# A layer kernel with a new order of its steps, and four matrix products a body whose result nobody reads

## The chip, the cores and the metric

The kernel runs on one core of a Trainium2 chip. A core has five engines that matter here: TensorE (PE in the profile, with its weight loads as PEld), VectorE (DVE), ScalarE (ACT), GpSimd (POOL) and SyncE (SP), which only starts DMA transfers. They run at the same time, each in the order of its own queue of instructions, and wait for each other by semaphores. The time is device microseconds (us) of one execution, the median of three.

## The reference, cut to what matters

The input is x, 32 sequences of 256 tokens with 128 features. The output is `x + attention(xn) + ffn(xn)` with `xn = layernorm(x)`.

The attention is a gated delta rule with 12 heads, keys of 64 and values of 128:

```python
q = silu(conv(xn @ Wq)); k = silu(conv(xn @ Wk)); v = silu(conv(xn @ Wv))   # causal, 4 taps a channel
gk = -exp(A_log) * softplus(xn @ Wgk + dt_bias); beta = sigmoid(xn @ Wb + b_b)
q, k = l2norm(q) * scale, l2norm(k)
def step(S, (qt, kt, vt, bt, gt)):
    S = S * exp(gt)
    delta = (vt - kt @ S) * bt
    S = S + outer(kt, delta)
    return S, qt @ S
o = o * rsqrt(mean(o * o) + 1e-5) * g_norm_weight
o = o * g * sigmoid(g)          # g = xn @ Wg
out = o @ Wo
```

The feed-forward part quantises its input, its weights and its hidden layer in blocks of 16 to a 4-bit grid, and computes `(silu(gate) * up) @ w_down` with 352 hidden features.

## The kernel before, in words

A sequence of 256 tokens is two tiles of 128. Within a tile the recurrence is not run token by token. The kernel forms the 128x128 matrices of key-key and query-key products with their decays, inverts the triangular one (in blocks of 32), and carries the state S from the first tile to the second. All tensors are f32, and each f32 product is two MATMUL rows in the trace.

The work of one sequence is cut into some 270 **steps**, and the table `ORDER` (line 30) lists them once. A step is `(name, index, offset)`. Body `it` of the unrolled loop, for `it` from -2 to 31, executes every step for sequence `it + offset`. So a body finishes one sequence (offset 0: the block inversion's last products MY, MZ, MX, the recurrence SE and SO, the gate and output products GP, OT, WO), does the first part of the next (offset 1: the projections QK and VP, their convolutions, the norms, the matrices GR, the lanes) and normalises the one after (offset 2: LN, LN2, XN). Every engine walks the same table and executes its own share of each step, in the table's order. Nothing else decides the order.

Names used below; a name with `r` at its end is the step in which ScalarE or VectorE reads what the product of that name left in PSUM:

- QK 0 to 5 (line 1126) and VP 0 to 5 (line 1159) project keys with queries, and values, two heads at a time. QKr and VPr (lines 648, 670) are ScalarE's first tap. **QKt and VPt** (line 863) are VectorE's other three taps, six instructions each. QKs and VPs are the SiLU.
- QT (line 1135) transposes keys and queries, QTr (659) squares them, QN (928) sums the squares. SSr, CJ turn the sums into factors.
- ZB, ZBr, ZBe, ZBg, GC: the decay and beta values. GC (line 1112) needs ZBg. DDg (POOL, line 545), DD (PE, 1118) and DDr (ACT, 642): the decay matrices.
- GR 0 to 5 (PE, lines 1143 and 1144) and GRr 0 to 11 (DVE, line 958): the matrices.
- LOUT, LLOAD, LANEP 0 to 7 (POOL, lines 558 to 571), STORE, TSTORE, FETCH, TFETCH (SP): the 32x32 diagonal blocks go to DRAM, come back one block to a partition, are inverted by GpSimd, and go back. MY, MZ, MY2, MX, MZ2 put the blocks of the inverse together. MY 0 waits for TFETCH, MZ 0 for FETCH.
- SE 3 to 18 and SO 5 to 18: the recurrence, a pipeline over the heads. A step SE is up to four products into bank BE (lines 1254, 1261, 1266, 1270), read by ScalarE (lines 727 to 736). A step SO is up to three into bank BO (1284, 1290), read by VectorE (1003, 1005, 1009). The third product of SE n needs line 1003 of SO n-1.
- SQ, OS, OG: the output's norm and gate. KT, KTr: transposed keys. FU, FUm, HQ, HT, YO: the feed-forward part. XQ0 0 and 1, XQ: the input's quantisation (VectorE, in two parts) and its transpose.
- LN: statistics of the sequence after next (VectorE, lines 879 to 881). XR: the load of x for the residual. YOr (line 1033): the last addition.

The products other than SE and SO take one of six PSUM banks in turn (`ring_plan`, line 97, goes through the table and hands out the banks). A step that takes a bank waits until the reader of its last content is done: in the kernel before, QK 3 takes the bank that VPt 0 gives back, and QT 2 the one that DDr 0 gives back.

Of the kernel before, what the change touches and what calls it, by code (L numbers as in the profile page):

```python
# [29 lines left out]
ORDER = (  # L30
    ("QK", 0, 1), ("ZB", 0, 1), ("ZBr", 0, 1), ("VT", 2, 0), ("QK", 1, 1), ("LANEP", 6, 0), ("QKr", 0, 1),
    ("QKt", 0, 1), ("VPs", 5, 0), ("VP", 0, 1), ("LANEP", 7, 0), ("ZBe", 0, 1), ("VPr", 0, 1), ("ZBg", 0, 1),
    ("VPt", 0, 1), ("DDg", 0, 1), ("VT", 5, 0), ("QKr", 1, 1), ("QKt", 1, 1), ("QK", 2, 1), ("GC", 0, 1),
    ("VTr", 2, 0), ("GCr", 0, 1), ("QKr", 2, 1), ("QKt", 2, 1), ("STORE", 0, 0), ("TSTORE", 0, 0), ("QKs", 0, 1),
    ("FETCH", 0, 0), ("TFETCH", 0, 0), ("VTr", 5, 0), ("QK", 3, 1), ("DDg", 1, 1), ("QT", 0, 1), ("QKs", 1, 1),
    ("VT", 3, 0), ("QKr", 3, 1), ("QTr", 0, 1), ("QKt", 3, 1), ("QK", 4, 1), ("QKr", 4, 1), ("QN", 0, 1),
    ("QKs", 2, 1), ("DDg", 2, 1), ("VTr", 3, 0), ("QKt", 4, 1), ("QT", 1, 1), ("VP", 1, 1), ("QTr", 1, 1),
    ("QK", 5, 1), ("DD", 0, 1), ("QKs", 3, 1), ("QKr", 5, 1), ("DD", 1, 1), ("VPr", 1, 1), ("DDr", 0, 1),
    ("DDr", 1, 1), ("VT", 4, 0), ("DD", 2, 1), ("DDg", 3, 1), ("QT", 2, 1), ("DDr", 2, 1), ("QTr", 2, 1),
    ("VP", 2, 1), ("VTr", 4, 0), ("VPr", 2, 1), ("DD", 3, 1), ("QN", 1, 1), ("QT", 3, 1), ("DDr", 3, 1),  # L40
    ("MY", 0, 0), ("VPt", 1, 1), ("MY", 1, 0), ("MYr", 0, 0), ("MZ", 0, 0), ("SSr", 0, 1), ("QKt", 5, 1),
    ("GR", 0, 1), ("CJ", 0, 1), ("QTr", 3, 1), ("MYr", 1, 0), ("MZr", 0, 0), ("GR", 1, 1), ("VPt", 2, 1),
    ("GRr", 0, 1), ("GRr", 1, 1), ("QKs", 4, 1), ("MZ", 1, 0), ("GRr", 2, 1), ("DDg", 4, 1), ("MZr", 1, 0),
# [1300 lines left out]
```

How the kernel before makes its waits and increments, by code:

```python
        @block.sync  # L405
# [5 lines left out]
                sp.dma_start(wzb[:, 0:NH], Wgk).then_inc(s_wload, 16)  # L411
                sp.dma_start(wzb[:, NH:2 * NH], Wb).then_inc(s_wload, 16)
                for n, c in enumerate((conv_k, conv_q)):
                    sp.dma_start(ckq[:, n, :, :], c.rearrange("(p c) t -> c p t", c=P)).then_inc(s_wload, 16)
                sp.dma_start(zbias[:, 0:NH], dt_bias.partition_broadcast(P)).then_inc(s_wload, 16)
                sp.dma_start(zbias[:, NH:2 * NH], b_b.partition_broadcast(P)).then_inc(s_wload, 16)
                sp.dma_start(negA[:, :], A_log.partition_broadcast(P)).then_inc(s_wload, 16)
                sp.dma_start(wv[:, :], Wv).then_inc(s_wval, 16)
                sp.dma_start(cvv[:, :, :], conv_v.rearrange("(h c) t -> c h t", c=P)).then_inc(s_wval, 16)
                sp.wait_ge(s_setp, 1)
                hsf = hs[:, :, :].rearrange("p t i -> p (t i)")
                for n, w in enumerate((w_gate, w_up)):
                    dst = wraw[:, 3 * n:3 * n + 3, :]
# [7 lines left out]
            def iteration(it):  # L432
                for kind, a, i in of(it):
                    if kind == "LN" and not zero(i):
                        sp.wait_ge(s_xn, i)
                        sp.dma_start(xin[:, :, :], x_v[i]).then_inc(s_x, 16)
                    if kind == "XR":
                        if not zero(i):
                            sp.wait_ge(s_yr, i)
                        sp.dma_start(xres[:, :, :], x_v[i]).then_inc(s_xres, 16)
                    if kind == "YOr":
```

## Time and profile before

| | |
|---|---|
| median of 3 runs | 2799.27 us (2799.01 to 2800.21) |
| the profiled execution | 2799.01 us, span 2797.3 us |
| PE busy, share | 2573.2 us, 92% |
| DVE busy | 2424.2 us, 87% |
| ACT busy | 2274.7 us, 81% |
| POOL busy | 1611.4 us, 58% |
| mean granted TensorE clock | 0.949 |
| chain that ended last | PE 75%, DVE 13%, ACT 8%, issue 2%, POOL 1% |

The span goes from the first to the last instruction; the profiled execution took 1.7 us more than it. A busy time is the time in which an engine had an instruction in work. The chain is followed back from the last instruction, at each step to what released it. The granted clock is a share of full speed: 1.00 is 2.4 GHz, 0.50 is 1.2 GHz.

### The profile page before, as it was taken

To read this page: it belongs to the slowest core of one execution; us is meant where nothing else is said; L and a number is where in the kernel's file an instruction comes from. 1 tells how busy PE (TensorE), PEld (TensorE's weight loads), DVE (VectorE), ACT (ScalarE), POOL (GpSimd) and SP (SyncE) were. 2 spreads that over 40 slices of the span, in tenths; PEclk is the share of its full clock that TensorE was granted. 3 is DMA by queue.
4 is the path that set the end of the run, shared out by engine and by line. 5 is a ranking of instruction groups with operands and counts; after the bars stand their busy time and mean duration, and the time that the engine had idled before them with its cause. 6 is when DMAs were issued, how large, how long until landed. Compare 5 with 4: busy or idle time off the path is not lost.

```text
span 2797.3 us, 73430 instructions
## 1 busy us (share of the span) xinstructions
PE 2573.2 (92%) x25423; PEld 2096.6 (75%) x25423; DVE 2424.2 (87%) x6817; ACT 2274.7 (81%) x7010; POOL 1611.4 (58%) x2418
## 2 busy tenths in 40 slices
PE   5799999999999999999999999999999999999987
PEld 3577877778777778777778777778777778777776
DVE  7888889888989888999888989888989888899872
ACT  4588888888888888888888888888888888888874
POOL 3565555665555665556665556665556665556660
PEclk8799999999999999999999999999999999999997
DMA  2110111110111111121111111111111101211101
GB/s 69 23 38 17 37 38 39 25 38 17 37 38 31 33 35 19 37 39 27 37 29 25 37 39 25 38 24 29 38 38 25 38 21 33 38 38 25 36 17 25
DMA packets 319326, 90.28 MB, mean 32 GB/s; under 512 B 283057, under 2 KB 310001, under 8 KB 318961
## 3 DMA queue, kind: packets, MB, share of 16 engines
q1 hardware_dynamic: 318960, 85.59, 15.6%
q8 instruction: 207, 3.39, 0.5%
q14 instruction: 159, 1.29, 0.2%
HBM read 46.76 MB, written 38.80 MB: 31 GB/s over the span
## 4 chain that ended last, share of the span: by engine, by line
PE 75%; DVE 13%; ACT 8%; issue 2%; POOL 1%; DMA 0%; SPq 0%; DVEq 0%; ACTq 0%; POOLq 0%
PE bank_o L1284 6%; DVE KQ L863 6%; PE ring L1314 6%; PE ring L1176 6%; PE ring L1143 6%; PE bank_e L1254 4%; PE ring L1159 4%; PE ring L1135 4%; PE bank_e L1266 3%; DVE vc L863 3%; PE bank_e L1261 3%; PE bank_e L1270 3%; PE bank_o L1290 3%; PE ring L1297 3%; PE ring L1126 3%; PE ring L1118 3%
## 5 line engine op out<-in xcount | busy, mean ns | idle before, releaser
L566 POOL TENSOR_TENSOR laneA<-laneA,laneT 96x30 f32<-96x30 f32 (+14 forms) x960 | 497.0, 518 | 75.3
L563 POOL TENSOR_TENSOR laneT<-laneA 96x30 f32<-96x30 f32 (+14 forms) x960 | 490.6, 511 | 68.0
L863 DVE SCALAR_TENSOR_TENSOR vc<-ring,cvv,vc 128x255 f32<-128x255 f32 (+2 forms) x1152 | 465.5, 473 | 13.3 <-ACT vc L670 10.0
L863 DVE SCALAR_TENSOR_TENSOR KQ<-ring,ckq,KQ 128x255 f32<-128x255 f32 (+2 forms) x1152 | 459.6, 472 | 4.7
L551 POOL TENSOR_TENSOR sqk<-sse,phalf 128x8 f32<-128x8 f32 x96 | 157.4, 1640 | 344.8 <-DVE sse L933 344.8
L958 DVE SCALAR_TENSOR_TENSOR UP<-ring,cj,gm 128x256 f32<-128x256 f32 x768 | 317.2, 476 | 14.0 <-PE ring L1143 11.7
L1126 PE MATMUL ring<-xnT,wqk 128*128 128x256 f32 x768 | 250.4, 458 | 85.8 <-DVE vc L863 85.3
L545 POOL TENSOR_TENSOR gm<-g,mle 128x512 f32<-128x512 f32 x192 | 200.9, 1068 | 187.6 <-DVE UP L958 177.2
L1003 DVE SCALAR_TENSOR_TENSOR V<-bank_o,eG,V 128x128 f32<-128x128 f32 x384 | 134.1, 349 | 184.5 <-PE bank_o L1290 131.1
L762 ACT ACTIVATE junk<-V 128x128 f32<-128x128 f32 x768 | 232.5, 311 | 55.7 <-ACT V L736 40.6
L576 POOL TENSOR_TENSOR rO<-ov,mhalf 128x8 f32<-128x8 f32 x96 | 177.5, 1849 | 137.7 <-DVE ov L1014 137.6
L1126 PEld LDWEIGHTS ring<-xnT,wqk 128*128 128x128 f32 x768 | 162.4, 231 | 108.5 <-DVE vc L863 88.6
L1284 PE MATMUL bank_o<-Sb,KQ 128*128 128x128 f32 x1536 | 239.6, 279 | 1.1 <-DVE V L1009 1.0
L1025 DVE SCALAR_TENSOR_TENSOR V<-V,rO,ring 128x128 f32<-128x128 f32 x768 | 214.3, 340 | 23.5 <-POOL rO L576 22.5
L648 ACT ACTIVATE KQ<-ring,ckq 128x256 f32<-128x256 f32 x384 | 164.2, 491 | 82.8 <-PE ring L1126 82.8
L687 ACT ACTIVATE V<-ring,sqk 128x128 f32<-128x128 f32 x768 | 219.8, 385 | 0.0
L727 ACT ACTIVATE eps<-bank_e 128x128 f32<-128x128 f32 x384 | 104.4, 272 | 135.7 <-PE bank_e L1270 55.3
L1284 PEld LDWEIGHTS bank_o<-Sb,KQ 128*128 128x128 f32 x1536 | 202.2, 192 | 14.2 <-DVE V L1009 12.1
L1159 PE MATMUL ring<-xnT,wv 128*128 128x256 f32 x768 | 206.8, 393 | 1.9 <-DVE vc L863 1.9
L1314 PEld LDWEIGHTS ring<-wo,otb 128*128 128x128 f32 x1536 | 188.9, 192 | 17.0 <-issue 15.3
L1118 PE MATMUL ring<-gm,mgt 128*128 128x512 f32 x384 | 197.7, 596 | 2.0 <-DVE UP L958 1.8
L1254 PEld LDWEIGHTS bank_e<-V,UP 128*128 128x128 f32 x768 | 125.5, 190 | 97.1 <-ACT V L736 40.0
(159 smaller groups left out, 7758.9 us busy)
## 6 DMA issues: line engine op xcount, KB each, us to landing
to_lanes<-UP SPq DMA_DIRECT2D x128, 96.0 KB, 2.8
laneA<-to_lanes SPq DMA_DIRECT2D x32, 384.0 KB, 3.5
from_lanes<-laneA SPq DMA_DIRECT2D x32, 384.0 KB, 3.0
UP<-from_lanes SPq DMA_DIRECT2D x128, 96.0 KB, 3.2
turned_lanes<-laneX SPq DMA_DIRECT2D x32, 288.0 KB
N<-turned_lanes SPq DMA_DIRECT2D x96, 96.0 KB, 3.4
xin<-_attn_hidden_states_dram SPq DMA_DIRECT2D x32, 128.0 KB, 3.2
xres<-_attn_hidden_states_dram SPq DMA_DIRECT2D x32, 128.0 KB, 3.4
```

The source lines that it names most:

```text
L563: link(nc.gpsimd.tensor_tensor(t, A[:, 0:m, j:j + 1].broadcast_to([LANES, m, n]), A[:, j:j + 1, j + 1:BLK].broadcast_to([LANES, m, n]), AL ...
L566: link(nc.gpsimd.tensor_tensor(w, w, t, ALU.add))
L687: ins = nc.scalar.activation(values(t, h), b[:, n * P:(n + 1) * P], ACT.Copy, scale=sqk[:, t * NH + h:t * NH + h + 1])
L762: ins = nc.scalar.activation(junk[:, t, :], values(t, h), ACT.Square, accum_out=ssO[:, t, h:h + 1])
L863: ins = nc.vector.scalar_tensor_tensor(acc[:, n, s:T], src[:, n * T:n * T + T - s], wt(n)[:, TAPS - 1 - s:TAPS - s], acc[:, n, s:T], ALU.m ...
L958: ins = nc.vector.scalar_tensor_tensor(UP[:, par(), NT * a + t, :, :], b[:, t * 2 * P:(t + 1) * 2 * P].rearrange("p (k n) -> p k n", k=2), ...
L1118: mm(b[:, :], mgt[:, :], decay(a).rearrange("p h t n -> p (h t n)"), start=True, stop=False)
L1126: ins = mm(b[:, w * T:(w + 1) * T], wqk[:, w, a * P:(a + 1) * P], xnT[:, par(), :], start=True, stop=True)
L1159: ins = mm(b[:, n * T:(n + 1) * T], wv[:, h * P:(h + 1) * P], xnT[:, par(), :], start=True, stop=True)
L1254: ins = mm(BE[:, 0:P], tri(NT * h), values(0, h), start=True, stop=True)
L1284: ins = mm(BO[:, w * P:(w + 1) * P], KQ[:, h // 2, w, P:2 * P], Sb[:, h % 2, :], start=True, stop=True)
L1314: ins = mm(y[:, t * P:(t + 1) * P], otb[:, a % 2, n, :], wo[:, h, :], start=False, stop=(a == 5 and n == 3))
```

## The change

It has two parts. The table `ORDER` is written anew: the same steps in another order (some with another offset, so that they are done one body earlier or later in the table, for the same sequence). And four steps named KW are added to it, with a branch for TensorE alone:

```diff
+KEEP = ((("CJ", 2, 1), ("KTr", 0, 1)), (("CJ", 2, 1), ("OS", 0, 1)), (("KW", 0, 0), ("SO", 5, 0)), ...
 ORDER = (
-    ("QK", 0, 1), ("ZB", 0, 1), ("ZBr", 0, 1), ("VT", 2, 0), ("QK", 1, 1), ("LANEP", 6, 0), ("QKr", 0, 1),
...
+    ("QK", 0, 1), ("VPs", 5, 0), ("ZB", 0, 1), ("QKr", 0, 1), ("ZBr", 0, 1), ("QKt", 0, 1), ("QK", 1, 1),
...
+                    if kind == "KW":
+
+                        if not zero(i):
+                            pe.wait_ge(s_or, cnt(i, len(O_SLOTS), 0))
+                        mm(BO[:, :], ident[:, :], wv[:, 0:4 * P], start=True, stop=True)
```

`KEEP` is read nowhere in the file. A KW step is one 128x128 by 128x512 product in f32 of the identity and the value weights into bank BO. It signals nothing, and SO 5 overwrites what it leaves. All four stand before SO 5 and have offset 0.

The steps of which the text below speaks stand as follows. TensorE, the start of a body (1126 and 1150 are QK, 1106 and 1130 ZB, 1167 and 1191 VT, 1159 and 1183 VP, 1112 and 1136 GC, 1135 and 1159 QT; the changed file's lines are 24 higher, from the KW branch on 29). Before:

```order
L1126 MATMUL ring<-xnT,wqk 128x256 x2
L1106 MATMUL ring<-wzb,xnT 128x24 x2
L1167 MATMUL ring<-ident,vc 128x128 x4
L1126 MATMUL ring<-xnT,wqk 128x256 x2
L1159 MATMUL ring<-xnT,wv 128x256 x2
L1167 MATMUL ring<-ident,vc 128x128 x4
L1126 MATMUL ring<-xnT,wqk 128x256 x2
L1112 MATMUL ring<-g,mle 128x24
L1113 MATMUL ring<-g,mgt 128x24
L1126 MATMUL ring<-xnT,wqk 128x256 x2
L1135 MATMUL ring<-ident,KQ 128x128 x4
```

TensorE, the same place in the changed kernel:

```order
L1150 MATMUL ring<-xnT,wqk 128x256 x4
L1136 MATMUL ring<-g,mle 128x24
L1137 MATMUL ring<-g,mgt 128x24
L1191 MATMUL ring<-ident,vc 128x128 x4
L1320 MATMUL bank_o<-wv,ident 128x512
L1183 MATMUL ring<-xnT,wv 128x256 x4
L1159 MATMUL ring<-ident,KQ 128x128 x4
L1191 MATMUL ring<-ident,vc 128x128 x4
L1320 MATMUL bank_o<-wv,ident 128x512
```

The first rows left out there are QK 0, ZB, QK 1 and a VT. QK 3 now stands ahead of GC and in the bank of another reader, two VP stand together, and a KW (line 1320) fills the row after two of the VT.

VectorE, from the matrices to the first steps of the recurrence (958 is GRr, 1003 with 1005 an SO step, 805 to 808 the second part of XQ0). Before:

```order
L958 SCALAR_TENSOR_TENSOR UP<-ring,cj,gm 128x256 x8
L1003 SCALAR_TENSOR_TENSOR V<-bank_o,eG,V 128x128
L1005 TENSOR_SCALAR qse<-bank_o,eG 128x128
L805 TENSOR_TENSOR qv<-qv,qc 128x256
L806 TENSOR_TENSOR qv<-qv,qc 128x256
L808 TENSOR_TENSOR xq<-qv,qs 128x256
```

The same place in the changed kernel:

```order
L982 SCALAR_TENSOR_TENSOR UP<-ring,cj,gm 128x256 x8
L829 TENSOR_TENSOR qv<-qv,qc 128x256
L830 TENSOR_TENSOR qv<-qv,qc 128x256
L832 TENSOR_TENSOR xq<-qv,qs 128x256
L1027 SCALAR_TENSOR_TENSOR V<-bank_o,eG,V 128x128
L1029 TENSOR_SCALAR qse<-bank_o,eG 128x128
```

The three instructions of XQ0 1 have moved from behind SO 6 to ahead of it. The statistics of LN, which stood between SO 7 and SO 8 before, have moved further up on VectorE, into the middle of GRr:

```order
L952 TENSOR_REDUCE ssr<-sq 128x4x2
L903 BN_STATS stats<-xin 128x6
L904 BN_AGGR mv<-stats 128x2
L903 BN_STATS stats<-xin 128x6
L904 BN_AGGR mv<-stats 128x2
L905 TENSOR_SCALAR veps<-mv 128x2
L982 SCALAR_TENSOR_TENSOR UP<-ring,cj,gm 128x256 x2
```

There they follow QN 5 and stand ahead of GRr 4.

## Rows read from the trace of the kernel before

**Rows 1.** The page: the span, and the granted clock in 40 slices.
```profile
span 2797.3 us, 73430 instructions
...
PEclk8799999999999999999999999999999999999997
```

**Rows 2.** Stretches: stretch, length, busy (instructions) of five engines, clock, DMA, GB/s.
```profile
1200.04:1284.12 84.08, 79.38 (x796) 64.73 (x795) 75.02 (x212) 70.98 (x220) 50.11 (x76) 0.96 0.17 32
1200.04:1242.88 42.84, 38.14 (x488) 28.62 (x487) 41.06 (x109) 36.65 (x88) 21.68 (x30) 0.92 0.22 40
...
1204.35:1221.00 16.65, 12.92 (x51) 8.86 (x52) 16.49 (x43) 14.49 (x37) 11.10 (x19) 0.79 0.51 92
1243.92:1282.70 38.78, 38.78 (x295) 33.83 (x293) 32.33 (x99) 33.01 (x131) 27.16 (x44) 1.00 0.11 23
```

**Rows 3.** Waits of PE: total us, times, longest.
```profile
PE ring L1126 <- DVE vc L863: 85.3, 32, 3.3
PE ring L1112 <- DVEq L906: 25.7, 31, 0.8
```

**Rows 4.** PE in order of time: start, us, instruction, [idle before it, releaser].
```profile
1207.58 2.07 PE L1126 MATMUL ring<-xnT,wqk 128*128 128x256 f32 x4 [2.64 <-DVE vc L863]
...
1215.22 1.02 PE L1118 MATMUL ring<-gm,mgt 128*128 128x512 f32 x2
1216.08 0.38 PE L1119 MATMUL ring<-negm,identb 128*128 128x512 bf16 x1
...
1220.08 0.66 PE L1135 MATMUL ring<-ident,KQ 128*128 128x128 f32 x4 [0.82 <-ACT gm L642]
```

**Rows 5.** ACT in order of time, same columns.
```profile
1218.14 1.28 ACT L642 ACT_TABLE_LOAD   x1
1219.43 1.57 ACT L642 ACTIVATE gm<-ring 128x512 f32<-128x512 f32 x3
...
1228.69 0.38 ACT L707 ACTIVATE N<-ring 32x256 f32<-32x256 f32 x1
1229.08 0.76 ACT L709 ACTIVATE UP<-ring 32x256 f32<-32x256 f32 x2
```

**Rows 6.** DVE in order of time, same columns.
```profile
1200.04 0.21 DVE L894 TENSOR_TENSOR z<-ring,zbias 128x48 f32<-128x48 f32 x1 [0.80 <-PE ring L1106]
...
1226.16 2.44 DVE L958 SCALAR_TENSOR_TENSOR UP<-ring,cj,gm 128x256 f32<-128x256 f32 x6 [0.38 <-PE ring L1143]
...
1242.88 0.35 DVE L1003 SCALAR_TENSOR_TENSOR V<-bank_o,eG,V 128x128 f32<-128x128 f32 x1 [0.20 <-PE bank_o L1284]
...
1243.41 0.41 DVE L805 TENSOR_TENSOR qv<-qv,qc 128x256 f32<-128x256 f32 x1
...
1244.32 0.42 DVE L808 TENSOR_TENSOR xq<-qv,qs 128x256 f32<-128x256 f32 x1
...
1246.03 0.29 DVE L879 BATCH_NORM_STATS2 stats<-xin 128x6 f32<-128x128 f32 x1
...
1247.11 0.17 DVE L881 TENSOR_SCALAR veps<-mv 128x2 f32<-128x2 f32 x1
```

**Rows 7.** PE in order of time in the recurrence and at the body's end.
```profile
1243.92 0.39 PE L1266 MATMUL bank_e<-V,UP 128*128 128x128 f32 x2
...
1245.64 0.49 PE L1254 MATMUL bank_e<-V,UP 128*128 128x128 f32 x2
1245.96 0.39 PE L1261 MATMUL bank_e<-eps,Kt 128*128 128x128 f32 x2
...
1282.70 1.03 PE L1126 MATMUL ring<-xnT,wqk 128*128 128x256 f32 x4
```

**Rows 8.** GpSimd's decay factors, and two groups of DMA issues on SP's queue.
```profile
1212.20 4.09 POOL L545 TENSOR_TENSOR gm<-g,mle 128x512 f32<-128x512 f32 x4
...
1213.16 2.25 SPq L486 DMA_DIRECT2D UP<-from_lanes  x4
1215.50 1.61 SPq L481 DMA_DIRECT2D N<-turned_lanes  x3
```

More of the change, by code:

```diff
@@ L25 @@
 TURNED = 3
+KEEP = ((("CJ", 2, 1), ("KTr", 0, 1)), (("CJ", 2, 1), ("OS", 0, 1)), (("KW", 0, 0), ("SO", 5, 0)), (("KW", 1, 0), ("SO", 5, 0)), (("KW", 2, 0), ("SO", 5, 0)), (("KW", 3, 0), ("SO", 5, 0)), (("ZBr", 0, 1), ("XQ0", 0, 1)), (("ZB", 0, 1), ("QK", 2, 1)), (("ZBr", 0, 1), ("QKt", 2, 1)), (("QK", 2, 1), ("FU", 0, 1)), (("GPr", 0, 0), ("OG", 0, 0)), (("GPr", 1, 0), ("OG", 1, 0)), (("GPr", 2, 0), ("OG", 2, 0)), (("GPr", 3, 0), ("OG", 3, 0)), (("GPr", 4, 0), ("OG", 4, 0)), (("GPr", 5, 0), ("OG", 5, 0)))
 WEIGHTS_AT = ("FU", 0)
@@ L30 @@
 ORDER = (
-    ("QK", 0, 1), ("ZB", 0, 1), ("ZBr", 0, 1), ("VT", 2, 0), ("QK", 1, 1), ("LANEP", 6, 0), ("QKr", 0, 1),
[L32 to L40, printed above, removed]
@@ L41 @@
-    ("MY", 0, 0), ("VPt", 1, 1), ("MY", 1, 0), ("MYr", 0, 0), ("MZ", 0, 0), ("SSr", 0, 1), ("QKt", 5, 1),
-    ("GR", 0, 1), ("CJ", 0, 1), ("QTr", 3, 1), ("MYr", 1, 0), ("MZr", 0, 0), ("GR", 1, 1), ("VPt", 2, 1),
-    ("GRr", 0, 1), ("GRr", 1, 1), ("QKs", 4, 1), ("MZ", 1, 0), ("GRr", 2, 1), ("DDg", 4, 1), ("MZr", 1, 0),
[3 rows of a table removed]
-    ("MY2r", 1, 0), ("GRr", 4, 1), ("GR", 3, 1), ("SE", 3, 0), ("GRr", 5, 1), ("GRr", 6, 1), ("SSr", 2, 1),
[20 rows of a table removed]
-    ("LANEP", 4, 1), ("OTr", 4, 0), ("HT", 1, 1), ("WO", 4, 0), ("LANEP", 5, 1), ("OTr", 5, 0), ("WO", 5, 0),
@@ L69 @@
-    ("KTr", 1, 1), ("HTr", 0, 1), ("HTr", 1, 1), ("VPt", 5, 1), ("YOr", 0, 0), ("VPs", 4, 1),
+    ("QK", 0, 1), ("VPs", 5, 0), ("ZB", 0, 1), ("QKr", 0, 1), ("ZBr", 0, 1), ("QKt", 0, 1), ("QK", 1, 1),
+    ("ZBe", 0, 1), ("VT", 3, 0), ("VTr", 3, 0), ("QKr", 1, 1), ("QK", 2, 1), ("QK", 3, 1), ("QKr", 2, 1),
+    ("ZBg", 0, 1), ("GC", 0, 1), ("DDg", 0, 1), ("VT", 2, 0), ("QKt", 1, 1), ("KW", 0, 0), ("GCr", 0, 1),
+    ("DDg", 1, 1), ("QKr", 3, 1), ("QKs", 0, 1), ("VP", 0, 1), ("VP", 1, 1), ("QKt", 2, 1), ("QT", 0, 1),
@@ new lines @@
+    ("VTr", 2, 0), ("VT", 5, 0), ("KW", 1, 0), ("QKs", 1, 1), ("QT", 1, 1), ("VPr", 0, 1), ("QTr", 0, 1),
+    ("VPr", 1, 1), ("VP", 2, 1), ("QKt", 3, 1), ("QTr", 1, 1), ("TSTORE", 0, 0), ("DDg", 2, 1), ("VT", 4, 0),
+    ("VTr", 5, 0), ("VPr", 2, 1), ("QK", 4, 1), ("QKs", 2, 1), ("VPt", 1, 1), ("DD", 0, 1), ("KW", 2, 0),
+    ("KW", 3, 0), ("VPt", 2, 1), ("TFETCH", 0, 0), ("QT", 2, 1), ("QKr", 4, 1), ("DD", 1, 1), ("QKs", 3, 1),
+    ("DDr", 0, 1), ("DD", 2, 1), ("QTr", 2, 1), ("MY", 0, 0), ("DDr", 1, 1), ("VTr", 4, 0), ("QN", 0, 1),
@@ new lines @@
+    ("MY", 1, 0), ("DDg", 3, 1), ("MY", 2, 0), ("VPt", 0, 1), ("MYr", 0, 0), ("QK", 5, 1), ("QN", 1, 1),
+    ("DDr", 2, 1), ("FETCH", 0, 0), ("QN", 2, 1), ("MZ", 0, 0), ("QKr", 5, 1), ("QT", 3, 1), ("QKt", 4, 1),
+    ("SSr", 0, 1), ("DD", 3, 1), ("MZr", 0, 0), ("MY2", 0, 0), ("QKt", 5, 1), ("QTr", 3, 1), ("GR", 0, 1),
+    ("MYr", 1, 0), ("DDr", 3, 1), ("QKs", 4, 1), ("CJ", 0, 1), ("VPs", 0, 1), ("QN", 3, 1), ("GRr", 0, 1),
+    ("QKs", 5, 1), ("GRr", 1, 1), ("GR", 1, 1), ("GRr", 2, 1), ("MZ", 1, 0), ("QT", 4, 1), ("DDg", 4, 1),
@@ new lines @@
+    ("MY2r", 0, 0), ("SSr", 1, 1), ("GRr", 3, 1), ("GR", 2, 1), ("DDg", 5, 1), ("MZr", 1, 0), ("QT", 5, 1),
[4 rows of a table added]
+    ("CJ", 2, 1), ("GRr", 8, 1), ("VPs", 1, 1), ("GR", 5, 1), ("GRr", 9, 1), ("MX", 2, 0), ("GRr", 10, 1),
+    ("GRr", 11, 1), ("XQ0", 1, 1), ("MZ2r", 1, 0), ("SE", 6, 0), ("SO", 6, 0), ("VP", 3, 1), ("VPr", 3, 1),
+    ("SE", 7, 0), ("SO", 7, 0), ("XQ", 0, 1), ("MY2r", 2, 0), ("XQr", 0, 1), ("SE", 8, 0), ("SO", 8, 0),
+    ("FU", 0, 1), ("LOUT", 0, 1), ("SQ", 8, 0), ("FUr", 0, 1), ("SE", 9, 0), ("LLOAD", 0, 1), ("FUm", 0, 1),
[14 rows of a table added]
@@ L70 @@
+    ("OTr", 3, 0), ("VPr", 5, 1), ("OT", 5, 0), ("STORE", 0, 1), ("OTr", 4, 0), ("WO", 3, 0), ("VPs", 4, 1),
+    ("WO", 4, 0), ("HQ", 3, 1), ("OTr", 5, 0), ("HT", 0, 1), ("VPt", 5, 1), ("HT", 1, 1), ("HTr", 0, 1),
+    ("WO", 5, 0), ("HTr", 1, 1), ("YOr", 0, 0),
 )
```

41 rows, old and new, of the table ORDER are left out of this document.

## The prediction

> **What bounds the kernel now.** I read the page first: the granted clock is at full speed in hardly a slice, so TensorE loses some of it again and again, not in one place [rows 1]. The stretches come next. From one ZB to the next a body takes 84.08 us; in it PE is busy 79.38 us, DVE 75.02 and ACT 70.98 [rows 2]. No single engine bounds the body, so I cut it in two. In the first 42.84 us DVE is busy 41.06 and PE 38.14. From 1243.92 to 1282.70 PE is busy all the 38.78 us at clock 1.00, and DVE 32.33 [rows 2]. The front half is VectorE's, the back half TensorE's. PE's waits say the same: QK waits for VPt 32 times, 85.3 us in all, and GC for the decay values 31 times, 25.7 us [rows 3]; behind SO 7 there is no wait of PE worth a row.
>
> In time order: QK 3 waits 2.64 us for VPt 0, to get its bank back. Then the clock has dropped: four matmul rows of QK take 2.07 us there and 1.03 us at the body's end, so that is 1.2 against 2.4 GHz. At 1220.08 PE waits once more, 0.82 us, for ScalarE's DDr 0 (bank of QT 2) [rows 4, 7], which stands behind a table load of 1.28 us [rows 5]. In the 16.65 us from 1204.35 to 1221.00 PE is busy 12.92 us at a mean clock of 0.79, DVE 16.49 us [rows 2].
>
> **The change, part by part.** I put t = 0 where QK 0 starts: one body before 1282.70, at 1198.62 [rows 7, 2].
>
> *The four KW.* One is an f32 product over 512 columns, as DD's first; DD's second product starts 0.86 us behind the start of that [rows 4]. So 4 x 0.86 = 3.44 us of PE time a body. They stand in the front, where PE has 42.84 - 38.14 = 4.7 us free, and about 2.5 us more in the slow stretch (some 5 us of matmuls there would take half) [rows 2, 4]. I take nothing for them: PE's spare time in VectorE's half hides them. If that cover were gone they would cost all of 3.44 us. They wait for nothing late (BO's last reader is SO 18 of the body before), and in the front nobody waits for bank BO before SO 5.
>
> *The clock.* QK 3 no longer waits for VPt 0: VPt 0 now stands behind VPt 2, and PE has KW 0 and 1, two VP and two VT to do. The longest wait left at the start is GC's, about 1.2 us, since less is queued ahead of it. I expect the clock to stay up. What is that worth? Between 1207.58 and the table load PE and ACT were on the path, so up to 2.5 us get free at 1220. But DVE has no idle time to give back there: up to SO 6 it waits 0.38 us for GR 0 and 0.20 us for SO 6 [rows 6]. The gain in VectorE's half is at most these 0.6 us.
>
> The Trainium skill ("TensorE: Matmul & The Clock Gate", section on oscillation in real kernels) counts the extra wall time of a cold stretch as its length times one minus the ratio of the clocks. Here that would make the whole 2.5 us a body a gain, against the 0.6 us that DVE's rows allow; it is a rival below.
>
> *VectorE's half.* What DVE has to do from ZBr to GRr 11 is the same set of steps as before: six QKt, VPt 0 to 2, six QN, twelve GRr, SO 5, the first half of XQ0. VPt's place among them shifts no work out of the half. Two pieces come in. LN lasts from 1246.03 to 1247.28, 1.25 us, and now stands ahead of GRr 4. XQ0 1 lasts from 1243.41 to 1244.74, 1.33 us, and now stands ahead of SO 6 [rows 6]. Of waits, the 0.38 us before GRr 0 mostly stays (GR 0 takes the bank of QKt 5, the DVE step shortly ahead of it: I keep 0.2), and the 0.20 us goes. One is new: QN 4 needs QTr 4. QT 4 takes the bank of GRr 1 instead of having a free one, and on ScalarE QTr 4 stands behind MY2r 0 and MZr 1, whose three copies take 0.38 + 0.76 us [rows 5]. DVE gets there early, since QN 4 now comes right behind GRr 3. That is between 0 and 1.1 us (the three copies all exposed); I take 0.7, as the queue ahead is full. SO 6 started its first instruction at 1242.88, and gave its result at 1243.23, t = 44.6 [rows 6]. Now: 44.6 + 1.25 + 1.33 + 0.7 - 0.4 = 47.5; some tenths less, as decay values and sums at the front no longer alternate with late ones (0 to 0.9; I take 0.8, from DVE's idle links in its 42.84 us, of which 1.8 us were not busy). So t = 46.7.
>
> *The hand-over.* SE 7's third product needs that result. It ran at 1243.92, t = 45.3, 0.7 us behind it [rows 6, 7]. Now it starts at 46.7: 1.4 us later. The bounds: 45.8 with no wait on DVE at all, 47.5 with every term.
>
> *TensorE's half.* Behind that product the same products remain in both orders (FU, GP, OT, WO, VT 0 and 1, two KT, XQ, MZ2, YO, HT, VP 4 and 5, SE and SO to 18): 38.78 us. So DVE's relief from LN there buys nothing. The small waits inside can change. The start of SE 8 takes 0.32 us for two rows that take 0.22 elsewhere [rows 7], and there are some eight of that kind, 0.9 us. At best they all go. At worst new ones come: SE 13, SO 13 and SE 14 now follow with no product between, so that ScalarE's four reads and two squares stand between them (0.5 us), the same at SE 16 (0.5), and SO 11 comes behind VPt 3 and SO 10 on DVE (0.5); against the 0.9 that is 0.6 more in all. I take zero.
>
> *GpSimd and the queue of SP.* LANEP 6 and 7 and STORE are in the table one body earlier, but in GpSimd's own order they follow LANEP 5 as before. The decay factors start at 1212.20, t = 13.6, the first ready a microsecond later [rows 8]; DD 0 comes to PE at about t = 15, so POOL does not stop it. On SP, TFETCH and FETCH change places. FETCH's four issues (2.25 us) were first and TFETCH's three (1.61 us) second [rows 8]. Now MY 0 may start a little earlier and FETCH is issued at about t = 18, and lands at about 23; MZ 0 is behind QK 5, which waits for VPt 0 until t = 21 and then comes to 23.5. That fits with half a microsecond in hand, and it costs nothing while DVE bounds that half. The new place of XR makes SP wait for the end of the body, ten microseconds ahead of the STORE behind it: nothing.
>
> **The sum.** A body: KW 0, clock at most inside the DVE terms, VectorE's half +1.4, TensorE's half 0: 84.08 + 1.4 = 85.5 us. There are 31 bodies with both a finishing and a beginning sequence: 31 x 1.4 = 43 us. The first two and the last bodies are chains of waits on which the order hardly acts; nothing for them. The profiled execution took 2799.0 us for a span of 2797.3, within 0.3 us of the median. So 2799 + 43 = 2842 us.
>
> **Rivals.**
> 1. *The recurrence stalls too.* VectorE's half as above, and the 0.6 us of waits in TensorE's half on top: 2.0 us a body, 2799 + 62 = 2861 us. For it: back-to-back SE and SO. Against it: the table's other distances are like those before.
> 2. *Faster: PE's small waits in the back half go.* VectorE's half without any wait ends at t = 45.8, 0.5 us later for PE, and the 0.9 us of small waits vanish, because YO, GP and the VT stand where they fill them. Then 0.4 us less a body, 2799 - 12 = 2787 us. It decides from the point where the third product of SE 7 comes earlier than t = 46.2. For it: VectorE's steps ahead of PE's banks (QKt first) feed PE earlier. Against it: 1.25 + 1.33 us of added DVE work in a half where DVE is busy 41.06 of 42.84 us.
> 3. *The slow clock is on the path in full.* 31 x 2.5 = 78 us less: 2721 us. For it: PE and ACT hand on to each other from 1207 to 1220. Against it: DVE's full row beside it [rows 2]. This is what the Trainium skill's sum for cold time would give.
> 4. *The KW are not hidden,* because PE becomes the bound in the front as well: 31 x 3.44 = 107 more, 2906 us. Against it: 4.7 us of idle time.
> 5. *It comes out even:* the added DVE work costs what the small waits give back, 2794 to 2805 us.
>
> **How the numbers follow.** The forecast 0.44, rival 1 0.18, rival 4 0.05, rival 2 0.15, rival 3 0.05, rival 5 0.13. A measurement here tells 0.2%, 6 us, from no change. So faster 0.20, same 0.13, slower 0.67. The range goes from 2780 (rival 2, with a little more) to 2868 (rival 1, with a tenth a body more); rivals 3 and 4 are outside, with a tenth of the chance. The likeliest case alone would be 2820 to 2860.
>
> **What would show it.** In the new profile: the clock above 0.97 in the mean and no stretch of a body at half speed (right: the KW and the new order hold it); four rows at bank_o<-wv a body, of 0.86 us each from start to start, with PE waits left around them; DVE busy for 44 us or more of the stretch from ZBr to SO 6, and PE waiting for line 1003's successor ahead of the third product of SE 7 (right: the hand-over is later). If PE has no wait there and SE 7's third product runs before t = 45.5, the DVE terms were wrong, and the time is below 2799. If PE is busy throughout the front, rival 4 holds. If waits of half a microsecond stand before SE 14 and SE 16, it is rival 1.

## The result, and the profile after

The changed kernel takes 2867.9 us (median of 4, 2865.6 to 2872.0), the kernel before beside it 2799.1 us (2793.9 to 2800.2): 1.0251 times as long, 95% interval 1.0233 to 1.0269. That is 69 us more, where 43 were forecast, and at the very top of the range (2780 to 2868). The page of the profiled execution has these rows, to be laid beside [rows 1] and the table of before:

```profile
span 2871.5 us, 73819 instructions
...
PE 2652.8 (92%) x25679; PEld 2086.6 (73%) x25679; DVE 2419.4 (84%) x6817; ACT 2289.1 (80%) x7010; POOL 1634.4 (57%) x2418
...
PEclk8899999999999999999999999999999999999997
...
PE 45%; DVE 27%; POOL 13%; issue 6%; DMA 4%; ACT 3%; SPq 2%; DVEq 0%; POOLq 0%; ACTq 0%
```

The mean clock rose from 0.949 to 0.984; the row of digits can't tell, since a 9 is anything from 90%. PE's share of the chain of waits fell from 75% to 45%. VectorE, GpSimd and the transfers came into it: work that had lain beside the chain now is part of it.

I read one body from the start of its QK 0 (1230.36) to that of the next (1316.38): 86.02 us, against 84.08. The stretches, with columns as in [rows 2]:

```profile
1231.78:1275.98 44.20, 41.21 (x502) 29.02 (x501) 42.41 (x117) 39.18 (x91) 21.85 (x30) 1.00 0.21 44
1276.38:1316.38 40.00, 39.16 (x292) 34.16 (x293) 31.56 (x93) 31.16 (x127) 27.85 (x44) 1.00 0.09 18
```

The first runs from ZBr to SO 6 (42.84 us before), the second from the third product of SE 7 to QK 0 (38.78 us before, with PE busy in all of it; now PE is idle in 0.84 us). Both halves are longer, not only VectorE's. PE in order of time in this body:

```profile
1236.50 1.02 PE L1320 MATMUL bank_o<-wv,ident 128*128 128x512 f32 x2
1238.82 1.13 PE L1183 MATMUL ring<-xnT,wv 128*128 128x256 f32 x4 [0.43 <-DVE KQ L887]
...
1276.38 0.49 PE L1290 MATMUL bank_e<-V,UP 128*128 128x128 f32 x2 [1.01 <-DVE V L1027]
...
1278.20 0.49 PE L1278 MATMUL bank_e<-V,UP 128*128 128x128 f32 x2 [0.22 <-ACT V L760]
...
1286.78 0.71 PE L1308 MATMUL bank_o<-Sb,KQ 128*128 128x128 f32 x4 [0.18 <-DVE V L1033]
...
1294.33 0.49 PE L1278 MATMUL bank_e<-V,UP 128*128 128x128 f32 x2 [0.44 <-ACT V L760]
```

Line 1320 is a KW, with waits of PE behind it. Line 1290 is the third product of SE 7, late by VectorE at t = 46.02 (t as in the prediction). The last three rows are the starts of SE 8, SO 11 and SE 14: small waits in the half that had none worth a row. VectorE in this body, from QN 4 to SO 6:

```profile
1262.22 0.69 DVE L952 TENSOR_REDUCE ssr<-sq 128x8 f32<-128x512 f32 x1 [0.36 <-ACT sq L683]
...
1263.91 0.28 DVE L903 BATCH_NORM_STATS2 stats<-xin 128x6 f32<-128x128 f32 x1
...
1265.07 0.88 DVE L982 SCALAR_TENSOR_TENSOR UP<-ring,cj,gm 128x256 f32<-128x256 f32 x2
...
1274.73 0.41 DVE L829 TENSOR_TENSOR qv<-qv,qc 128x256 f32<-128x256 f32 x1
...
1275.98 0.34 DVE L1027 SCALAR_TENSOR_TENSOR V<-bank_o,eG,V 128x128 f32<-128x128 f32 x1
```

QN 4 waits for ScalarE, LN takes 1.16 us to the next instruction's start and XQ0 1 takes 1.25, and the last row is the result that the hand-over needs, 0.2 us of waiting gone from in front of it [rows 6]. The waits of PE over the whole span (total, times, longest):

```profile
PE bank_e L1290 <- DVE V L1027: 30.9, 32, 1.0
PE bank_e L1278 <- ACT V L760: 22.2, 68, 0.4
```

This body is one of the shorter ones of the execution. ZBr's first instruction, with its durations and its first and last start, before and then after:

```profile
L894 DVE TENSOR_TENSOR z<-ring,zbias x32: 206/208/209, 14.8 to 2632.2; 128x48 f32<-128x48 f32 x32
```

```profile
L918 DVE TENSOR_TENSOR z<-ring,zbias x32: 207/208/209, 14.8 to 2703.5; 128x48 f32<-128x48 f32 x32
```

The 31 intervals between are 84.4 us in the mean before and 86.7 after, 2.3 us more; 31 x 2.3 = 71 us of the 74 us that the two spans are apart, so nearly all of the loss lies in the bodies. After, they go from 86.0 to 87.8 us, and once to 90.9. Behind the third product of SE 7 a body of the changed kernel takes 40.0 us, whether it is short or long (more by over 0.1 in two of 30 bodies, at most 40.6); what differs lies ahead of it. In 16 of the 30 bodies from QK 0 to QK 0 the chain goes through transfers (they take 87.0 us in the mean, the other 14 take 86.4), in the kernel before in none. It does in the next body (86.3 us; start, us, what):

```profile
1327.51 2.02 POOL laneX L595
1329.55 2.99 DMA turned_lanes<-laneX
1333.48 1.11 SPq L505
1334.64 0.53 SPq L510
...
1336.35 3.37 DMA UP<-from_lanes
...
1339.86 0.18 PE ring L1239
```

GpSimd's last lane step, TSTORE's transfer, TFETCH's issues (line 505), FETCH's (line 510) and its landing stand one behind the other, and MZ 0 (line 1239) starts on PE when it has landed. The prediction costed them at nothing. PE's waits for them over the span:

```profile
PE ring L1229 <- DMA N<-turned_lanes: 19.2, 8, 14.7
PE ring L1239 <- DMA UP<-from_lanes: 4.9, 12, 1.1
```

Of the first (MY 0, for TFETCH) 14.7 us are the last body's; the kernel before has such a wait there alone, 18.8 us. That leaves 9.4 us, 0.3 a body.

### The profile page after: what moved, and what is told of

Its sections match the earlier page's. It is cut to its first block, busy times and chain, and to the rows that moved or that the text cites. A ratio compares the mean times of both kernels' runs of the same rounds, so it can differ in the third digit from the quotient of the medians.

```text
span 2871.5 us, 73819 instructions
## 1 busy us (share of the span) xinstructions
PE 2652.8 (92%) x25679; PEld 2086.6 (73%) x25679; DVE 2419.4 (84%) x6817; ACT 2289.1 (80%) x7010; POOL 1634.4 (57%) x2418
## 4 chain that ended last, share of the span: by engine, by line
PE 45%; DVE 27%; POOL 13%; issue 6%; DMA 4%; ACT 3%; SPq 2%; DVEq 0%; POOLq 0%; ACTq 0%
DVE UP L982 7%; POOL laneT L587 5%; POOL laneA L590 5%; DVE vc L887 5%; DVE KQ L887 5%; PE bank_o L1308 4%; PE ring L1142 4%; PE ring L1200 4%; PE bank_e L1278 3%; PE ring L1167 3%; PE ring L1343 3%; PE bank_e L1290 3%; PE bank_e L1294 2%; PE bank_e L1285 2%; PE ring L1108 2%
## 5 line engine op out<-in xcount | busy, mean ns | idle before, releaser
L590 POOL TENSOR_TENSOR laneA<-laneA,laneT 96x30 f32<-96x30 f32 (+14 forms) x960 | 513.1, 534 | 75.2
L587 POOL TENSOR_TENSOR laneT<-laneA 96x30 f32<-96x30 f32 (+14 forms) x960 | 516.9, 538 | 68.0
L600 POOL TENSOR_TENSOR rO<-ov,mhalf 128x8 f32<-128x8 f32 x96 | 166.4, 1733 | 155.9 <-DVE ov L1038 155.4
L1167 PE MATMUL ring<-KQ 64*128 64x256 f32 x768 | 211.6, 405 | 9.9 <-issue 3.5
L1168 PE MATMUL ring<-KQ 64*128 64x256 f32 x768 | 212.7, 406 | 0.0
L694 ACT ACTIVATE vc<-ring,cvv 128x256 f32<-128x256 f32 x384 | 163.9, 490 | 52.5 <-PE ring L1183 52.5
```

Of the source, the lines that this page charges most:

```text
L587: link(nc.gpsimd.tensor_tensor(t, A[:, 0:m, j:j + 1].broadcast_to([LANES, m, n]), A[:, j:j + 1, j + 1:BLK].broadcast_to([LANES, m, n]), AL ...
L590: link(nc.gpsimd.tensor_tensor(w, w, t, ALU.add))
L1167: e_done = mm(even[:, o], KQ[krows(0), a, 0, ts], KQ[krows(0), a, :, ts], start=True, stop=True)
L1168: o_done = mm(odd[:, o], KQ[krows(1), a, 0, ts], KQ[krows(1), a, :, ts], start=True, stop=True)
```

## The experiments

Lines are each kernel's own: where a kernel was made from the changed one, they are 24 higher than in before. Each was timed beside the kernel before, whose median lay between 2797.5 and 2799.2 us.

**No KW (e1).** All four KW removed, the rest as changed.

```diff
-("KW", 0, 0), ("KW", 1, 0), ("KW", 2, 0), ("KW", 3, 0)
```

> The changed kernel without its four KW steps, all else the same. Theory H (VectorE bounds the front, the KW lie in TensorE's spare time there): no gain from taking them out, 0 us; if the clock falls again in the waits that are left, up to 0.5 us a body slower, so 2868 to 2883 us. Rival K (the KW are on the path, since TensorE is late in the front too): 31 x 3.44 = 107 us less at most, 2761; a quarter of that, 2841, would still show that one of the four is on the path.

2864.9 us (2862.0 to 2865.1), ratio 1.0234 [1.0218, 1.0249], clock 0.983. Without them the time is 3 us less, which the two intervals do not tell apart, and not 107. PE waits elsewhere instead:

```profile
PE ring L1142 <- DVE vc L887: 49.0, 32, 1.7
PE ring L1183 <- DVE KQ L887: 40.6, 32, 2.4
```

Line 1142 is DD: PE comes to it up to 1.7 us early and waits for VectorE. So the KW are hidden, and the clock stays up by the new order alone.

**The KW in the old order (e2).** What is the clock worth by itself?

```diff
 ("GC", 0, 1)
+("KW", 0, 0), ("KW", 1, 0), ("KW", 2, 0)
...
 ("DD", 2, 1)
+("KW", 3, 0)
```

> The kernel before, with the KW branch and four KW steps added, three between GC and QK 3, where PE waits 2.64 us for VPt 0, and one behind DD 2, ahead of the 0.82 us wait of QT 2. The order is otherwise that of before. Theory H: the clock stays up, TensorE and ScalarE are earlier, but VectorE has only 0.58 us of waits to give back in the front: 0 to 0.6 us a body less, 2780 to 2799 us. The rule of the clock gate in full: 2.5 us a body less, 2721 us. Rival K: 31 x 3.44 more where the steps do not fit into the waits, up to 2906 us.

2783.4 us (2781.8 to 2784.4), ratio 0.9944 [0.9929, 0.9959], clock 0.986. It beats both kernels, by 16 us against before: 0.5 us a body, net of what the KW themselves may cost there. That is inside the 0.6 us which VectorE's waits allowed, and far from 2.5.

```profile
PE ring L1135 <- DVE KQ L863: 49.4, 63, 1.2
PE ring L1112 <- DVEq L906: 25.2, 31, 1.3
```

The 85.3 us that QK waited for VPt [rows 3] became 3.3; 49.4 us of waits for the same engine stand at QT. In the mean of its bodies the stretch from ZBr to SO 6 went from 43.07 us (VectorE busy 41.07) to 42.57 (40.97), all of it at clock 1.00. VectorE still sets the half.

**The two pieces on VectorE taken back (e3, e4, e5).** In the changed kernel, XQ0 1 goes behind SO 6 (e3), LN behind SO 7 (e4), both (e5).

```diff
-("XQ0", 1, 1)
...
 ("SO", 6, 0)
+("XQ0", 1, 1)
```

```diff
-("LN", 0, 2)
...
 ("SO", 7, 0)
+("LN", 0, 2)
```

> The changed kernel with XQ0 1 (1.25 us of VectorE) moved back behind SO 6, as it was before the change. Theory H: the third product of SE 7 waits 1.01 us for SO 6 now; SO 6 comes 1.25 us earlier, so the wait goes: 1.0 us a body, 31 us, 2837 us. Rival C (the recurrence and ScalarE set the back half anyway, and take the time back at SE 8, SO 11 and SE 14): under 0.3 us a body, 2859 or more.

> The changed kernel with LN (1.16 us of VectorE) moved back behind SO 7, as it was before the change. Theory H: SO 6 comes 1.16 us earlier and the wait of 1.01 us goes: 1.0 us a body, 31 us, 2837 us; behind SO 7 VectorE waits 1.28 and 1.47 us for TensorE, so LN is hidden there. Rival C: under 0.3 us a body, 2859 or more.

> The changed kernel with both XQ0 1 behind SO 6 and LN behind SO 7, the two places of before. With XQ0 1 alone the wait of the third product of SE 7 for SO 6 was gone (2830.6 us). Theory H as first stated (VectorE's work ahead of SO 6 counts only until that wait is gone): the second move brings nothing more, 2827 to 2833 us. Rival D (VectorE sets the whole front, and its banks and results release TensorE before SO 6 too): up to 1.16 us a body more, 2795 to 2815 us.

e3: 2830.6 us (ratio 1.0116 [1.0099, 1.0133]), 37 less. e4: 2840.2 (1.0150 [1.0135, 1.0165]), 28 less. e5: 2826.8 (1.0101 [1.0086, 1.0116]), 41 less. The two gains don't add: after the first the hand-over is no longer late. In e5 the third product of SE 7 (line 1290), at t = 44.66, has no wait in front:

```profile
1251.53 0.39 PE L1285 MATMUL bank_e<-eps,Kt 128*128 128x128 f32 x2
1251.75 0.39 PE L1290 MATMUL bank_e<-V,UP 128*128 128x128 f32 x2
```

Its body begins at 1207.09 and the next at 1291.66, so 39.9 us follow that product, where before had 38.78. The hand-over is 0.6 us earlier than in the kernel before in this body, and 0.4 in the mean of all; e5 is slower all the same, by 28 us. The lengthened TensorE half is 1.1 us a body: 31 x (1.1 - 0.4) = 22 us, where the profiled executions are 24 apart.

**What lengthens TensorE's half (e6, e8, e9).** All stand on the changed kernel with XQ0 1 behind SO 6 (e3). e6 puts a product between the back-to-back steps, e8 moves VPt 3 ahead of SO 9 so that SO 11 doesn't follow it; e9 is e5's table up to SO 7 and before's behind it.

```diff
 ("SO", 13, 0)
+("GP", 1, 0)
...
 ("SE", 14, 0), ("SO", 14, 0)
-("GP", 1, 0)
```

```diff
+("VPt", 3, 1)
 ("SO", 9, 0), ("VPs", 2, 1)
-("VPt", 3, 1)
```

```diff
 ("SO", 7, 0)
-("XQ", 0, 1), ("MY2r", 2, 0), ("XQr", 0, 1), ("SE", 8, 0), ("SO", 8, 0), ("FU", 0, 1), ...
+("MY2r", 2, 0), ("LN", 0, 2), ("LOUT", 0, 1), ("KT", 0, 1), ("XQ", 0, 1), ("SE", 8, 0), ("SO", 8, 0), ...
```

> XQ0 1 behind SO 6 as in the run with 2830.6 us, and GP 1 (0.86 us of TensorE) moved from behind SO 14 to between SO 13 and SE 14, where TensorE waited 0.6 us for ScalarE's reads of SE 13. Theory C (the missing product there costs that wait): 0.4 to 0.6 us a body less, 2812 to 2818 us. Rival (the wait moves on to SE 15, which then follows SO 14 directly, with two SQ steps on ScalarE's queue): no change, 2828 to 2833.

> XQ0 1 behind SO 6 as in the run with 2830.6 us, and VPt 3 (2.34 us of VectorE) moved from behind SO 9 to ahead of it. SO 11 then no longer waits behind VPt 3 and SO 10 (0.26 us at MZ2 and SO 11 on TensorE), but SO 9 comes 2.3 us later, and the third product of SE 10 needs it: FU 1 with 1.19 us stands between. Theory C: a wait at SE 10 of up to 0.5 us takes its place, 2830 to 2840 us. Rival (VectorE has room enough): 0.26 us a body less, 2822 us.

> A table of two halves: up to SO 7 the changed kernel's order with XQ0 1 behind SO 6 and LN behind SO 7 (the run with 2826.8 us), behind it the order of the kernel before, with LANEP 6 and 7, STORE and XR where the changed one has them by offset. In the run with 2826.8 us SE 7's third product starts 44.66 us into a body of 84.57 us, so 39.9 us are behind it, against 38.8 us before the change. Theory C (the back half's order costs that 1.1 us: the waits at SE 8, SO 11 and SE 14): a body of 83.5 us, 31 x 1.1 = 34 us less, 2793 us. Rival (the lane chain or the front's tail sets the body, so the back's waits are only slack shown there): no change, 2822 to 2832 us.

e6: 2826.4 us (1.0100 [1.0083, 1.0117]), 4 less than e3, which the intervals do not tell apart: the wait at SE 14 (0.44 us) was filled, and two of 0.2 us came behind it. e8: 2837.6 (1.0144 [1.0129, 1.0159]), 7 more than e3: the wait moved to an earlier step. Neither was the cause by itself. e9: 2813.3 (1.0050 [1.0035, 1.0065]), 13.5 less than e5. That is about half of what e5 still had to lose. e9's waits name two places (total, times, longest):

```profile
PE ring L1136 <- DVEq L930: 30.5, 31, 1.8
...
PE ring L1150 <- DVEq L1059: 17.2, 30, 0.6
```

GC waits for the decay values (25.7 us before [rows 3]), and QK 0 for the bank of the last YOr, a wait that neither kernel has: `ring_plan` gives QK 0 the bank that KTr 1 frees in the kernel before and OTr 4 in the changed one, and the mixed table hands it YO's. One body's half of TensorE, and the QK 0 at which that body began:

```profile
1248.48:1287.99 39.51, 38.94 (x294) 33.80 (x293) 32.94 (x100) 31.94 (x130) 27.86 (x45) 1.00 0.10 20
...
1203.48 1.13 PE L1150 MATMUL ring<-xnT,wqk 128*128 128x256 f32 x4 [0.57 <-DVEq L1059]
```

Laid beside the kernel before from start to start, matmul by matmul, this half differs in one place alone: its last product starts 0.74 us later, and that is QK 0. 38.78 + 0.74 = 39.5. So the three waits at SE 8, SO 11 and SE 14 are gone with the old order behind SO 7, all 1.1 us of them, and the mix of the two tables takes 0.74 of it back (31 x 0.74 = 23 us). Without it the half would be the 38.8 us that were expected, but a table without that wait was not run.

**The transfers (e7).** e3, with FETCH ahead of TFETCH on SP as it was in the kernel before.

```diff
 ("TSTORE", 0, 0)
+("FETCH", 0, 0)
...
-("FETCH", 0, 0)
```

> XQ0 1 behind SO 6 as in the run with 2830.6 us, and FETCH moved ahead of TFETCH on SP's queue, as before the change. Bodies take between 84.8 and 86.1 us there (once 86.9), and the long ones are those in which MZ 0 waits for FETCH to land. Theory F (the exchanged transfers cost the mean 0.4 us a body): the bodies even out near 84.8, 2815 to 2820 us. Rival (MY 0 then waits for TFETCH as long): no change or up to 1 us a body slower, 2828 to 2860.

2875.1 us (2870.7 to 2880.2), ratio 1.0276 [1.0257, 1.0295]: 45 us more than e3. My expectation was wrong.

```profile
PE ring L1229 <- DMA N<-turned_lanes: 52.0, 31, 15.8
```

MY 0 (line 1229) waits for TFETCH in every body, where the changed kernel has 19.2 us in 8 waits, 14.7 of it one wait. The changed kernel needs its exchange on SP: with TFETCH issued behind FETCH there is no slack in that chain.

**The two pieces alone, in the kernel before (e10).** XQ0 1 ahead of SO 6 and LN behind QN 5; no KW, nothing else.

```diff
 ("GR", 2, 1), ("QN", 5, 1)
+("LN", 0, 2)
...
+("XQ0", 1, 1)
 ("SO", 6, 0), ("VP", 3, 1)
-("XQ0", 1, 1)
...
 ("SO", 7, 0)
-("LN", 0, 2)
```

> The kernel before with two moves alone: XQ0 1 ahead of SO 6, and LN behind QN 5. No KW. Theory H: SO 6 comes 1.25 + 1.16 = 2.4 us later; SE 7's third product had 0.7 us in hand, and SO 6 waited 0.2 us for PE: so 1.5 to 1.7 us a body slower, 2846 to 2852 us. Rival (the back half takes it up in its 0.9 us of small waits): 0.7 us a body, 2820 us.

2860.3 us (2856.1 to 2864.7), ratio 1.0221 [1.0206, 1.0236]: 62 us more, 2.0 a body. The same two moves were worth 41 in the changed kernel. The excess shows in a wait that the changed kernel does not have and before has once, with 0.2 us:

```profile
PE ring L1118 <- POOL gm L545: 37.9, 32, 3.0
```

GpSimd in order of time gives the reason. LN has a part there, line 534, and it came to stand ahead of DDg 5 (the last row):

```profile
1253.63 1.64 POOL L551 TENSOR_TENSOR sqk<-sse,phalf 128x8 f32<-128x8 f32 x1 [1.72 <-DVE sse L933]
1258.48 0.70 POOL L534 TENSOR_TENSOR rstd<-veps,mhalf 128x2 f32<-128x2 f32 x1 [3.22 <-DVE veps L881]
1259.15 1.05 POOL L545 TENSOR_TENSOR gm<-g,mle 128x512 f32<-128x512 f32 x1
```

So GpSimd stands 3.22 us waiting for LN's statistics with the decay factors queued behind, and DD 5 on PE waits 1.15 us for them at 1260.35.

**The factors ahead of LN (e12), and XQ0 1 alone (e13).**

```diff
 ("QN", 5, 1)
+("DDg", 5, 1)
 ("LN", 0, 2)
...
-("DDg", 5, 1)
```

```diff
+("XQ0", 1, 1)
 ("SO", 6, 0), ("VP", 3, 1)
-("XQ0", 1, 1)
```

> The kernel before with the two moves of e10 (XQ0 1 ahead of SO 6, LN behind QN 5), and DDg 5 moved to just ahead of LN. e10 took 2860 us, 62 more than before, where the two pieces on DVE are worth 2.58 us less the 0.2 to 0.5 us of waits they can fill, of which the relief in the back half gives none back: some 46 to 54. Theory F: in e10 the GpSimd part of LN (line 534) came to stand ahead of DDg 5, so GpSimd waits 3.2 us for LN's statistics first, DD 5 waits 1.15 us for its factors on PE, and SO 5 and a GRr behind it wait 0.54 and 0.27 us on DVE. With DDg 5 ahead these 0.8 us a body go: 2860 - 25 = 2835 us (2830 to 2842), and PE's wait for POOL at line 1118 is gone. Rival L: the rest of e10's loss is the lane chain (LOUT, GpSimd's lanes, DDg 0), which starts later since GRr 11 is later, whatever DDg 5 does: 2855 to 2862, and the bodies keep alternating between 86.1 and 87.9 us.

> The kernel before with one move alone: XQ0 1 ahead of SO 6. It adds 1.33 us of DVE ahead of the step that hands over, minus the 0.20 us that SO 6 waited: +1.13 us a body, 31 x 1.13 = 35 us. The size theory of the prediction (each piece costs its length): 2799 + 35 = 2834 us (2828 to 2840). Rival: the recurrence catches some of it up, since SE 7's third product ran 0.7 us behind the result of SO 6, with other work of PE in between: then 0.7 us are free and the move costs 0.4 to 0.6 a body, 2811 to 2818 us. LN is not moved, so neither GRr 11 nor GpSimd's order changes, and no wait of PE for POOL is due.

e12: 2834.2 us (2831.1 to 2836.2), ratio 1.0129 [1.0114, 1.0144], 26 less than e10, and no wait of PE for GpSimd at line 1118 is among the largest. On GpSimd DDg 5 now follows at once:

```profile
1243.92 1.64 POOL L551 TENSOR_TENSOR sqk<-sse,phalf 128x8 f32<-128x8 f32 x1 [1.72 <-DVE sse L933]
1245.52 1.16 POOL L545 TENSOR_TENSOR gm<-g,mle 128x512 f32<-128x512 f32 x1
1249.26 0.69 POOL L534 TENSOR_TENSOR rstd<-veps,mhalf 128x2 f32<-128x2 f32 x1 [2.58 <-DVE veps L881]
```

Theory F holds; the lane chain was not the cause in e10. The changed kernel has DDg 5 ahead of LN too, so it doesn't pay this. e13: 2809.9 us (2808.2 to 2811.1), ratio 1.0043 [1.0027, 1.0060]: 12 us for XQ0 1 alone, 0.4 a body: the rival, a little below its range (2811 to 2818), and far from 1.13. Of its 1.33 us most went into slack that was there: 0.2 us of waiting at SO 6, and 0.7 us between that result and the product that needs it. So the price of both pieces in the kernel before, with the factors kept ahead, is 36.6 us (e12), 1.2 us a body: 0.4 for XQ0 1, and 0.8 for LN with what it brings.

**A version that should have beaten e2 (e11).** e2 with the last VP products moved back into the half of TensorE.

```diff
 ("MZ2", 2, 0)
+("VP", 3, 1)
 ("SE", 9, 0)
+("VPr", 3, 1)
 ("SO", 9, 0)
+("VPt", 3, 1)
```

(VP 2 with its reads goes where VP 3 stood, KTr 0 behind SO 10.)

> The kernel before with the four KW (2783.4 us), and one of VectorE's three VPt taken out of its half: VP 3 with its reads now stands between MZ2 and SO 10, VP 2 at the place VP 3 had, and KTr 0 behind SO 10. Theory H (VectorE bounds the front from ZBr to SO 6, TensorE the rest): the front is 2.35 us shorter on VectorE, as far as TensorE (3.2 us of waits there, less 0.9) and the transfers allow, the back gets 0.87 us of TensorE: 1.0 to 1.5 us a body less, 2737 to 2752 us. Rival (TFETCH's landing or the recurrence with 2.3 us more of VectorE in it takes it all): 2775 us or more.

2801.8 us (nine of ten executions from 2800.1 to 2804.7, one 5240.0), ratio 1.0012 [1.0002, 1.0022], 18 more than e2. It failed: the half that had no room took more than the front gave back. The hand-over comes 0.9 us earlier than in e2, and the half behind it is 1.5 us longer, of which the VP moved in is 0.87. PE gets a new wait there, for VPt 3 (line 1188 is FU), small but in every body:

```profile
PE ring L1188 <- DVE vc L863: 8.9, 31, 0.3
```

**The two halves in every kernel.** From each trace, the mean of 30 bodies: from the start of QK 0 to the third product of SE 7, and from there to the next QK 0.

| kernel | up to the product | behind it |
|---|---|---|
| before | 45.56 | 38.83 |
| e2, KW in the old order | 45.06 | 38.82 |
| e13, XQ0 1 alone | 45.87 | 38.92 |
| e12, both pieces, factors ahead | 46.63 | 38.92 |
| e10, both pieces | 47.67 | 38.93 |
| changed | 46.73 | 40.03 |
| e1, no KW | 46.49 | 40.03 |
| e4, LN back | 45.83 | 40.03 |
| e3, XQ0 1 back | 45.40 | 39.95 |
| e5, both pieces back | 45.19 | 39.93 |
| e9, e5 with the old order behind SO 7 | 45.23 | 39.55 |
| e6, e3 with GP 1 moved | 45.47 | 39.90 |
| e8, e3 with VPt 3 moved | 45.34 | 40.20 |
| e7, e3 with FETCH first | 47.01 | 39.95 |
| e11, e2 with VP later | 44.17 | 40.30 |

The late hand-over and the longer half of TensorE are two causes: in e10 the product comes 2.1 us later than before and the half behind it is 0.1 longer; in e5 it comes 0.4 us earlier and the half is 1.1 longer.

## Why the prediction came out as it did, point by point

- *Direction and mechanism.* Right: VectorE's half, with LN and XQ0 1 ahead of the step that hands over, delays the third product of SE 7, and nothing is given back behind it (e10, e12, e13: the half behind is 0.1 longer, not shorter). The wait for line 1027 stands where the prediction put it. Undoing the two moves takes 41 us off the 69 (e5), doing them alone costs 37 when GpSimd's order is kept (e12).
- *What bounds the kernel.* The two halves were right. One reading was not: that the clock is at full speed in hardly a slice [rows 1]. The changed kernel has the same digits but one, with the clock at 1.00 in both stretches; what showed the loss were the stretches (0.92 and 0.79 [rows 2]).
- *KW at nothing.* Right (e1: 3 us, within the noise). That they hold the clock, as the prediction had it, is so in the old order only; in the new one it stays up without them (0.983).
- *The clock at 0.6 us a body or less.* Right (e2: 0.5). Rivals 3 and 4 fall with these.
- *The hand-over, +1.4.* Over-sized in the body read: +0.7 (t = 45.3 to 46.02). SO 6 gave its result at 1275.98 + 0.34, t = 46.0, not 46.7. QN 4 waited 0.36 us, not 0.7 (0.3 less). LN and XQ0 1 took 1.16 and 1.25 to the next start, not 1.25 and 1.33 (0.2 less). The rest, 0.2, is what I had taken as 0.8 for VectorE's links at the front and came to 1.0. That it came near is luck: VectorE's idle time in the half did not shrink (42.84 - 41.06 = 1.78 us before, 44.20 - 42.41 = 1.79 after). Some 0.6 of it are instructions that GpSimd had held up in the kernel before and doesn't now (last section). 46.7 - 0.3 - 0.2 - 0.2 = 46.0.
- *TensorE's half, 0.* This is the step that failed: it measured +1.2 (38.78 to 40.00). The prediction had the waits, with the worst case at +0.6, and chose zero because the small waits of before would go. About half of them stayed, SE 8's start waits longer than before, and SE 14 and SO 11 came on top, as the prediction's worst case and rival 1 said; SE 16 did not. The products are the same ones in both halves. From start to start SE 8, SO 11 and SE 14 come 0.49, 0.40 and 0.71 us behind the matmul ahead of them, where 0.11, 0.06 and 0.11 are usual, and the second matmul of each comes 0.21 us behind the first, where 0.11 is usual: 1.6 us more than the usual. All other excess of that kind is 0.4 us, and in the kernel before it was 0.8 in all: 1.6 + 0.4 - 0.8 = 1.2, the whole term. (The rows of the stretches show 0.84 us as idle and 0.38 as busy, since a matmul's end is modelled.) It is the order behind SO 7: with the old one there (e9) all three are gone, and a late hand-over alone brings 0.1 (e10).
- *Transfers and SP, 0.* Also mis-sized. The mean body is 86.73 us and the one read 86.02: 0.7 us more, all of it ahead of the hand-over, and mostly in bodies whose chain goes through TSTORE, TFETCH and FETCH. The prediction had given the chain "half a microsecond in hand" from a single body. PE's waits for these transfers are 0.3 us a body. e7 shows how little slack the chain has: one exchange, 45 us. The prediction's own body of 84.08 was short of its mean, 84.43, by 0.35 as well, so what the two bodies read do not show is 0.71 - 0.35 = +0.4 a body.
- *The sum.* 0.7 + 1.2 + 0.4 = 2.3 us a body, times 31 = 71 us; the profiled executions are 74 apart, the medians 69. Forecast 1.4 x 31 = 43: one term was too large by 0.7, two too small by 1.6. That the sum came within 26 us is partly luck, since the errors point opposite ways.
- *Rival 1* (2861 us, chance 0.18) was nearest: its place was right, but for SE 16, and its price half of what it was. The forecast's place was right too, so both terms were at work at once, and the transfers beside them.

What stays open: why the transfers reach the chain in the changed kernel. It is not the late hand-over. In e5, where it is early, PE's waits for them are as long as in the changed kernel, and in e10, where it is latest, no body's chain goes through a transfer:

```profile
PE ring L1229 <- DMA N<-turned_lanes: 19.0, 7, 14.6
...
PE ring L1239 <- DMA UP<-from_lanes: 4.7, 10, 1.3
```

So it lies in the front table or the exchange on SP, but no kernel here altered the lane chain alone. The 15 us that e9 still loses against the kernel before (and 30 against e2) are placed by its trace, QK 0's wait of 0.74 us a body, and not tested.
